# Two layers of a graph network: edge steps with x1 first on ScalarE and the aggregates read in place

**Profiler page.** The page is one execution under the profiler, slowest core; times in us unless marked ns, Lnnn a source line. Parts: engine busy times, 40 slices in busy tenths (PEclk is TensorE's granted clock), DMA queues, the critical chain, the costliest instruction groups (busy, mean ns, idle before and its releaser), DMA issues. The chain is left out here.

```text
span 928.3 us, 19721 instructions
## 1 busy us (share of the span) xinstructions
PE 788.5 (85%) x4972; PEld 640.5 (69%) x4972; DVE 814.5 (88%) x2958; ACT 638.8 (69%) x2911; POOL 669.6 (72%) x702
## 2 busy tenths in 40 slices
PE   4789999999999999999999999884299978888781
PEld 3567777777777777777777888773187766666670
DVE  6999999999999999999999999882289988888892
ACT  3599999999999999999999999883011111111121
POOL 4267777777777777777777577777777777777754
PEclk9999999999999999999999999996599999999996
DMA  6256656655665665666565423351367766767640
GB/s 199 82 183 211 201 195 205 212 193 193 201 206 194 207 206 196 202 208 199 194 207 193 127 89 95 106 202 54 123 250 275 284 239 238 263 243 261 238 166 25
DMA packets 87717, 175.53 MB, mean 189 GB/s; under 512 B 16619, under 2 KB 33031, under 8 KB 81206
## 3 DMA queue, kind: packets, MB, share of 16 engines
q1 hardware_dynamic: 70422, 144.02, 45.3%
q0 software_dynamic: 15744, 29.71, 10.1%
q10 hardware_dynamic: 1440, 0.56, 0.2%
HBM read 105.88 MB, written 70.88 MB: 190 GB/s over the span
## 5 line engine op out<-in xcount | busy, mean ns | idle before, releaser
L664 ACT ACTIVATE junk<-ps 128x128 bf16<-128x128 f32 x884 | 232.1, 285 | 16.0 <-PE ps L527 9.7
L621 PE MATMUL ps<-work,w_cen 128*128 128x256 f32 x784 | 183.7, 388 | 33.5 <-DVE work L1114 33.5
L664 ACT ACTIVATION_READ_ACCUMULATOR junk<-ps 128x1 f32 x884 | 191.5, 217 | 0.0
L621 PEld LDWEIGHTS ps<-work,w_cen 128*128 128x128 f32 x784 | 146.5, 192 | 62.0 <-DVE work L1114 43.7
L415 POOL TENSOR_TENSOR work<-work,vec_raw 128x512 f32<-128x512 f32 x98 | 124.5, 1270 | 81.0 <-DVE work L1021 79.9
L527 PE MATMUL ps<-w_cen,xT 128*128 128x128 f32 x984 | 160.9, 296 | 0.0
L527 PEld LDWEIGHTS ps<-w_cen,xT 128*128 128x128 f32 x984 | 130.7, 198 | 29.2 <-issue 29.2
L1114 DVE TENSOR_TENSOR work<-coefs,ps 128x1024 f32<-128x1024 f32 x98 | 118.0, 1212 | 30.3 <-PE ps L615 30.2
L502 PE MATMUL ps<-w_cen,work 128*128 128x128 f32 x984 | 133.8, 280 | 5.2 <-ACT work L672 3.6
L1021 DVE SCALAR_TENSOR_TENSOR work<-ps,st,vec_raw 128x128 f32<-128x128 f32 x492 | 137.1, 338 | 0.4 <-ACT st L680 0.3
L379 POOL DMA_INDIRECT x_table<-agg_all,scat_i x98 | 106.5, 1086 | 34.6 <-issue 27.8
(11 more groups left out here) (138 smaller groups left out, 1452.8 us busy)
## 6 DMA issues: line engine op xcount, KB each, us to landing
coefs<-coef_line SPq DMA_DIRECT2D x49, 1024.0 KB, 4.8
rows<-in_x SPq DMA_DIRECT2D x97, 256.0 KB, 3.9
x_table<-work SPq DMA_DIRECT2D x97, 256.0 KB
out_rows<-outb SPq DMA_DIRECT2D x97, 256.0 KB
x_dst_table<-x_dst SPq DMA_DIRECT2D x98, 64.0 KB, 2.7
rows<-x_dst_table SPq DMA_DIRECT2D x24, 256.0 KB, 2.8
rows<-in_x,src_i POOLq DMA_INDIRECT x98, 3.3
same_prev<-mask_line SPq DMA_DIRECT2D x1, 1568.0 KB, 8.1
```

The lines of the kernel that those rows point to most:

```text
L621: last = pe.matmul(MT[b][:, 0:PAIR * D], w_cen[:, W_BASE + m, :], prod[:, b, m, :, :].rearrange("p t d -> p (t d)"), start=(m == 0), stop= ...
L664: last = nc.scalar.activation(junk[:, kind * CH + m, :], bank[:, cols(m, m + 1)], ACT.Square, accum_out=power[:, b, 1, TOP + kind * CH + m ...
```

**Timings so far.**

| what | value |
|---|---|
| time, median of 3 runs | 930.55 us (930.19 to 930.63) |
| profiled execution: time, span | 930.05 us, 928.3 us |
| busy share PE, DVE, ACT, POOL | 85%, 88%, 69%, 72% |
| chain that ended last, largest share | POOL 20% (rows L386 10%, out_rows L379 8%, x_table L379 1%) |
| GpSimd's first scatter of x1 | 520.53 us |
| its last scatter of x1 | 656.66 us |
| its first gather of x1 | 659.06 us |
| its last scatter of the output | 916.55 us |

**Task.**

```python
# layer 0
edge   = x[src] * (1 + softplus(coeff_raw) * edge_weight[:, None])
pooled = relu(layer_norm(edge @ pool_w + pool_b, ln_pool_g, ln_pool_b))
aggregate = maximum(segment_max(pooled, dst, num_segments=N), 0)
h  = concatenate([x, aggregate], -1) @ final_w + final_b
x  = layernorm(x + relu(layer_norm(h, ln_final_g, ln_final_b)))        # "x1"
# layer 1
coeff = comp[edge_type]                                                # 8 bases
aggs  = [segment_sum(x[src] * coeff[:, b:b+1], dst, N) for b in range(8)]
agg   = stack(aggs, 1) / maximum(deg, 1)[:, None, None]
out   = concatenate([agg.reshape(N, -1), x], -1) @ weight.reshape(-1, 128) + bias
x  = layernorm(x + out)
```

**Modification.** In edge steps ScalarE no longer copies the aggregates to `agg_now`; TensorE reads them in `agg_all`, and waits for the scan itself. ScalarE computes x1 right after the roots, and copies x1T (`turned`) behind the squares. TensorE transposes x1 (`turned`) behind the products of H, and multiplies by the root weights (`rooted`) at the end of the step. x1, which is written over the aggregates, waits for the H products of its own group instead of a transposition. In the last stage TensorE multiplies by the bases ahead of its transpositions of gathered rows, and waits for the two halves of the product one after the other.

```diff
--- before.py
+++ after.py
@@ -506,9 +506,6 @@
                 if is_dense(c, 0):
                     turned()
                     rooted()
-                else:
-                    rooted()
-                    turned()
                 if is_group(c, 0):
                     need(pe, S["act_a"], s)
                     pe.wait_ge(rows_in[slot], 16 * since(c + SLOTS, slot, SLOTS))
@@ -522,14 +519,18 @@
                 if is_group(c, 1):
                     pe.wait_ge(S["act_a"], s)
                     need(pe, S["dve_t"], s - 2)
+                    if not is_dense(c, 1):
+                        pe.wait_ge(S["dve_scan"], min((c - DENSE) * CH + 1, TILES))
                     pe.matmul(H[1 - b], ones3[:, :], bias3[:, :], start=True, stop=False, skip_group_check=True)
                     for m in range(CH):
                         last = pe.matmul(H[1 - b][:, cols(m, m + 1)], xT[:, 1 - b, m, :], w_cen[:, W_TOP, :],
                                          start=False, stop=is_dense(c, 1), skip_group_check=True)
                         if not is_dense(c, 1):
-                            last = pe.matmul(H[1 - b][:, cols(m, m + 1)], agg_now[:, 1 - b, m, :],
+                            last = pe.matmul(H[1 - b][:, cols(m, m + 1)], agg_all[:, (c - 1 - DENSE) * CH + m, :],
                                              w_cen[:, W_BOT, :], start=False, stop=True, skip_group_check=True)
                     last.then_inc(S["pe_b"], 1)
+                if not is_dense(c, 0):
+                    turned()
                 if is_tile(c, 2):
                     pe.wait_ge(S["dve_te"], s - LATE - 1)
                 if is_tile(c, 4):
@@ -547,6 +548,8 @@
                     pe.matmul(HE, ones3[:, :], pool_bias3[:, :], start=True, stop=False, skip_group_check=True)
                     pe.matmul(HE, xT[:, 1 - b, SRC, :], w_cen[:, W_POOL, :],
                               start=False, stop=True, skip_group_check=True).then_inc(S["pe_e"], 1)
+                if not is_dense(c, 0):
+                    rooted()
                 if c == TYPE_STEP:
                     pe.wait_ge(S["types_cast"], 1)
                     pe.wait_ge(S["dve_scan"], TILES)
@@ -607,6 +610,15 @@
             def step_c(s):
                 c = s
                 b = c % 2
+                if 0 <= c - 2 < PAIRS:
+                    need(pe, S["dve_sum"], s - 3)
+                    for m in range(NB):
+                        if m % HALF == 0:
+                            pe.wait_ge(S["dve_prod"], 2 * (s - 2) + m // HALF + 1)
+                        last = pe.matmul(MT[b][:, 0:PAIR * D], w_cen[:, W_BASE + m, :],
+                                         prod[:, b, m, :, :].rearrange("p t d -> p (t d)"),
+                                         start=(m == 0), stop=(m == NB - 1), skip_group_check=True)
+                    last.then_inc(S["pe_m"], 1)
                 if c < PAIRS:
                     slot = c % GATHER_SLOTS
                     need(pe, S["dve_prod"], 2 * (s - len(GX) + 1))
@@ -614,14 +626,6 @@
                     for n in range(PAIR):
                         last = pe.transpose(GX[c % len(GX)][:, cols(n, n + 1)], gathered[:, slot * PAIR + n, :], ident[:, :])
                     last.then_inc(S["pe_g"], 1)
-                if 0 <= c - 2 < PAIRS:
-                    pe.wait_ge(S["dve_prod"], 2 * (s - 1))
-                    need(pe, S["dve_sum"], s - 3)
-                    for m in range(NB):
-                        last = pe.matmul(MT[b][:, 0:PAIR * D], w_cen[:, W_BASE + m, :],
-                                         prod[:, b, m, :, :].rearrange("p t d -> p (t d)"),
-                                         start=(m == 0), stop=(m == NB - 1), skip_group_check=True)
-                    last.then_inc(S["pe_m"], 1)
                 if 0 <= c - 3 < PAIRS:
                     pe.wait_ge(S["dve_sum"], s - 2)
                     need(pe, S["dve_y"], s - 4)
@@ -694,7 +698,10 @@
                     if is_group(c, 4):
                         act.wait_ge(S["act_q"], s - 1)
                         act.wait_ge(S["dve_m"], s - 3)
-                        need(act, S["pe_c"], s - 5)
+                        if is_dense(c, 4):
+                            need(act, S["pe_c"], s - 5)
+                        else:
+                            act.wait_ge(S["pe_b"], s - 3)
                         if is_dense(c, 4) and is_dense(c, 6):
                             act.wait_ge(x1_stored[b], 16 * since(c, 4 + b, 2))
                         for m in range(X1_ACT):
@@ -722,11 +729,6 @@
                         nc.scalar.copy(xT[:, b, 0:n, :].rearrange("p c d -> p (c d)"), XT[:, cols(0, n)]) \
                             .then_inc(S["act_a"], 1)
 
-                def aggregates():
-                    act.wait_ge(S["dve_scan"], min((c - DENSE + 1) * CH + 1, TILES))
-                    need(act, S["pe_b"], s - 1)
-                    nc.scalar.copy(agg_now[:, b, :, :], agg_all[:, bass.ds((s - DENSE) * CH, CH), :])
-
                 if c < DENSE:
                     turned()
                     roots()
@@ -735,13 +737,11 @@
                     squares()
                     rows_turned()
                 else:
-                    if is_group(c, 0):
-                        aggregates()
                     roots()
-                    turned()
                     first_layer()
                     rows_turned()
                     squares()
+                    turned()
                     rooted()
                 r = line_of(c, 3)
                 if r is not None:
@@ -1043,7 +1043,10 @@
                 def first_layer():
                     if is_group(c, 4):
                         dve.wait_ge(S["dve_m"], s - 3)
-                        need(dve, S["pe_c"], s - 5)
+                        if is_dense(c, 4):
+                            need(dve, S["pe_c"], s - 5)
+                        else:
+                            dve.wait_ge(S["pe_b"], s - 3)
                         if is_dense(c, 4) and is_dense(c, 6):
                             dve.wait_ge(x1_stored[b], 16 * since(c, 4 + b, 2))
                         for m in range(X1_ACT, CH):
```

**Estimate beforehand.** GpSimd was taken to bound the kernel from its first edge scatter on; 0.5 us for each of four cycles before it, and about 0 for the aggregates' copy and last stage, gave +2.0 us: 932.5 us, range 929.3 to 934.8.

**Outcome.** About level: a run takes 0.17% more time than it did.

| | before | after |
|---|---|---|
| median, in one series on the same chips | 929.58 us (26 runs) | 930.92 us (25 runs) |
| ratio after to before, 95% interval | | 1.0017 (1.0009 to 1.0024) |
| profiled execution: time, span | 930.05, 928.3 us | 930.22, 928.4 us |
| VectorE's variance (L948) of step 98 | 493.56 | 494.35 |
| from there to GpSimd's first scatter of x1 | 26.97 us | 28.77 us |

The change makes the kernel slower by 0.17%, 1.6 us. (A ratio here is estimated over all runs; it is not the quotient of the two medians.) The profiled pair differs by 0.2 us only, as its four pieces show: the dense part, which the change doesn't touch, ended 0.79 us later, the steps before the first scatter took 1.80 us more, and the two stretches behind it took 1.74 and 0.68 us less.

The account below looks back on a forecast made before the run.

Parts of the forecast that it names:

- What bounds the kernel: From its first edge scatter on, GpSimd sets the time; other engines count only up to that scatter and in VectorE's short tail.
- The main cause: Steps 98 to about 104: x1T copy ahead of the Y squares adds 0.5 us in each of four cycles, delaying the first scatter.
- The copy of the aggregates: Edge steps around the first scatter: removing ScalarE's copy gives about 0, as it lies beside VectorE's chain to L1011.
- later edge steps get faster, but GpSimd doesn't see it: Edge steps behind the first scatter: they get faster, but this brings GpSimd no gain in time.
- a term for it: How GpSimd's transfers fall against VectorE's work: can shift the sum by 1 to 2 us either way.
- The last stage: Last stage: VectorE fills its short tail and the new TensorE order takes nothing off it; priced at 0.
- The strongest way to the other side: Five ScalarE steps each lose the 0.57 us copy, scatters start 2.9 us sooner: 927.7 us; faster had chance 0.13.
- The sum: Whole kernel: +2.0 us, giving 932.5 us, range 929.3 to 934.8.
- slower: Whole kernel: outcome slower by more than 0.2%, given a chance of 0.51.

**Why the prediction was right in its direction, and where it was off.**

**What bounds the kernel: right.** The prediction held that GpSimd, with its indirect transfers back to back, sets the time from its first scatter of x1 on, so that the engines' pace counts only up to that scatter. In the changed kernel, too, GpSimd waited 6.9 us before the first scatter, and from there to 881 us never more than 0.5 us between transfers, apart from 1.4 us ahead of the first gather. What this left out is that VectorE can make the transfers themselves longer (below).

**The main cause: the right mechanism, but its price in time held only in part.** The kernel is 1.6 us slower because the new order within the edge steps lets GpSimd's first scatter start 1.8 us later; with the old order put back the loss is gone. The prediction said that the x1T copy, moved between the H squares and the Y squares, would lengthen the cycle between ScalarE and VectorE's variance by about 0.5 us in each of four steps, 2.0 us in all. In the traces the four cycles from step 98 on took 5.90, 5.77, 5.63 and 5.69 us before and 6.19, 6.20, 6.19 and 6.20 us after, and the way from the variance of step 98 to the first scatter went from 26.97 to 28.77 us: +1.8. With only the orders within the edge step put back, the steps took 5.60 to 5.63 us, the way 26.45 us, and the kernel 0.9972 of the time before (0.9959 to 0.9986), where the change as a whole is at 1.0017. That is about 4.2 us between the two, of which 2.3 us are the first scatter's delay; the traces have 1.6 us of longer scatters and 0.9 us in the last stage for the rest, but those two are one trace each and vary by as much.

That it is the place of the x1T copy that makes the steps long is shown for the steps: with this copy alone moved behind the Y squares, three of the four took 5.63 us. It is not shown for the time, which stayed at 1.0013 (1.0004 to 1.0023). In that kernel's trace the first of the four steps took 7.38 us, because TensorE ran at a granted clock of 0.57 in it, where the other traces have 1.00, and the products of H took 2.00 instead of 1.16 us.

Nor does the order cost the same in every surrounding. The four kernels that have the last stage's new order differ in two things only, but for what x1 waits for:

| ratio to the kernel before (first scatter after the variance; scatters' time above 0.98 us) | ScalarE copies the aggregates | read in place |
|---|---|---|
| old order within the edge step | 0.9992 (26.91; 8.31) | 0.9972 (26.45; 6.69) |
| new order | 0.9995 (28.81; 6.71) | 1.0017 (28.77; 8.27) |

With the copy kept, the new order delays the first scatter by 1.9 us and yet costs only 0.0003, about 0.3 us; with the aggregates read in place it costs 4.2 us. Each ratio is known to about 0.001, so that the two costs differ clearly. The delay of the first scatter is there both times (1.9 and 2.3 us). What turns the balance in these traces is how long VectorE holds up the scatters behind it: 1.6 us less with the copy, 1.6 us more without. Why it goes one way and then the other stays open.

**The copy of the aggregates: nearly right for the steps, wrong for the time.** The prediction gave its removal "about 0" because it lay beside VectorE's chain from the last square over variance and root to L1011. With the in-place reads alone the steps got 0.43 us shorter in sum, and with the copy put back into the changed kernel they stayed at 6.20 us. But the kernel with the in-place reads alone took 0.9977 of the time (0.9966 to 0.9988), 2.1 us less, and in the new order the removal costs as much: 0.9995 with the copy, 1.0017 without. The step that failed is "later edge steps get faster, but GpSimd doesn't see it". It doesn't see them as waits for data, but its scatters take longer when VectorE holds them up: the 98 scatters took 10.24 us above their usual 0.98 us in the kernel before, 8.27 in the changed one, 7.26 with in-place reads alone, 6.71 with the copy put back. A shift of VectorE's 0.68 us operations against GpSimd's beat of 1.29 us can move this sum. The prediction had a term for it, 1 to 2 us either way; over the eight kernels it ran from 4.5 to 10.2 us, and over the seven that keep the edge steps' beta from 6.7 to 10.2, with 1.9 us between two traces of the same code. With one trace for each kernel, the sums are no proof of what the sum is in the mean.

The Trainium skill, SBUF — State Buffer, section "SBUF: two separate sides", says that VectorE and GpSimd share one pair of SBUF ports, taken as a lock for the whole instruction by a VectorE operation in a 2-port mode, or by one with two SBUF inputs against a GpSimd operation that reads SBUF, and that GpSimd can't write DMA descriptors while VectorE holds the pair in a 2-port mode. The trace agrees on the blocking, here with two SBUF inputs: scatters that started under such an operation ended about 0.86 us after it, and leaving one such operation of a step out, the addition of beta, brought the 10.24 us (8.31 in the second trace of the same code) down to 4.53 and the kernel to 0.9973. The page says that a DMA issued by GpSimd is blocked until about 115 ns after the end of the VectorE operation; what this trace shows is the end of GpSimd's own instruction, 0.86 us after it. The two need not be the same span, and for these scatters the 0.86 us count.

**The last stage: priced at 0, not settled.** Alone it measured 0.9992 (0.9983 to 1.0001). That GpSimd paces it was right; from the first gather to the last output scatter it took 256.0 to 257.0 us in five traces with the new order and 256.8 to 257.6 in three with the old. It brought no loss.

**The strongest way to the other side** was that five copies of 0.57 us come off, 927.7 us. As a mechanism it fell: with the in-place reads alone the first scatter came 0.43 us sooner after the variance of step 98, and not 2.9. But a kernel that is faster by nearly as much exists within the change: in-place reads and the last stage's order without the new step order took 925.59 us beside 928.1 us for the kernel before on the same chip.

**The sum.** It predicted +2.0 us (932.5) against a baseline of 930.55, the median of the first three runs; the ratio says +1.6 us. The term that made the sum, the first scatter's delay, measured +1.8 us. What lies behind that scatter was priced at 0, and by the ratio it comes to about -0.2 us in sum; but it holds terms of 1 to 2 us each (how the scatters fall against VectorE's work, perhaps the last stage) that happened to cancel. The same delay in the kernel with the copy put back came with 0.9995. So the closeness is in good part luck. And 1.0017 (1.0009 to 1.0024) lies within 0.2%, to which the prediction gave a chance of 0.36, and not in the "slower" that it held to be likelier (0.51).

**What to carry to other kernels.**

Before an operation is moved within a step, write down the cycle that closes over both engines, for every kind of work that goes through that step (here the dense groups' Y squares share six steps with the edge groups): what lies in the shadow of a wait costs almost nothing there, and costs time once it is moved out of it (here the x1T copy of 0.7 us, 0.3 to 0.6 us a step). Where an engine that is "off the path" can hold up the transfers that set the time, its schedule matters all the same: here the removal of one copy that lay almost wholly in the shadow came out as 2 us less in one order of the step and 2 us more in another. A change is then worth measuring in both surroundings, and one trace of each is too few to say where the time went.

**What the runs showed of the hardware.**

A GpSimd indirect scatter of x1 takes 0.98 us. If it starts in the first 0.5 us of a 128x512 fp32 operation of VectorE with both inputs in SBUF (0.68 us), it ends 0.84 to 0.94 us after that operation instead: 127 of 128 such scatters in the eight traces. (The other one started 0.02 us after an L972, took 0.98 us, and the operation took 0.74 us.) If it starts later in the operation, it takes its usual 0.98 us or hardly more.

Scatters that started just before such an operation came out two ways. Up to 0.23 us before the addition of beta (L1040), 19 of 20 were held up, the longest to 1.76 us; from 0.25 us on, none was, as at 591.46 in the kernel before with L1040 at 591.77 (0.98 us). Before L972, 23 of 24 within the same 0.23 us were not held up. A likely reason, which no run separates, is the operation just ahead of L1040: L1050, which also has two inputs in SBUF, takes 0.34 us and starts 0.26 us before it (559.26 and 559.52), so that those scatters started while it ran.

The kernel before spent 10.2 us over its usual time in 98 scatters, 22 of the 23 long ones in this way (8.3 in a second trace of the same code up to the last stage), which is more than the whole change was about.
